# Attention and a mixture of experts on one core: small loads, W2's copy, the norms' buffers and the row loads take other places

**Trace summary.** One profiled execution on the slowest core, in us unless ns is written; L12 is line 12 of the kernel. 1 busy time (PEld: TensorE's weight loads), 2 busy tenths in 40 slices (PEclk: granted clock), 3 DMA queues, 4 the chain that ended last, 5 costly groups with the idle time before them and its releaser, 6 DMA issues.

```text
span 639.1 us, 11460 instructions
## 1 busy us (share of the span) xinstructions
PE 565.0 (88%) x3982; PEld 227.1 (36%) x3982; DVE 234.8 (37%) x663; ACT 545.1 (85%) x597; POOL 228.8 (36%) x252
## 2 busy tenths in 40 slices
PE   3888389863699999979999999999997979999995
PEld 2642024210234344343444443434334334443321
DVE  5740786830233333212232222322232562222383
ACT  6879188854499999999999999999999969999994
POOL 2571047777777730047312221122103234342000
PEclk9978589878699999959999999999995989999998
DMA  6367941276454665434444435444333545351221
GB/s 162 123 199 218 412 157 51 76 185 180 102 119 99 144 149 114 101 90 119 102 129 112 138 79 143 102 119 117 91 120 103 137 136 162 110 158 55 77 73 40
DMA packets 101557, 81.54 MB, mean 128 GB/s; under 512 B 54083, under 2 KB 92502, under 8 KB 100694
## 3 DMA queue, kind: packets, MB, share of 16 engines
q1 hardware_dynamic: 94838, 71.26, 41.3%
q0 software_dynamic: 6656, 9.48, 4.5%
HBM read 57.03 MB, written 28.39 MB: 134 GB/s over the span
## 4 chain that ended last, share of the span: by engine, by line
PE 67%; DVE 8%; issue 7%; ACT 7%; DMA 6%; SPq 3%; POOL 2%; ACTq 0%; DVEq 0%
PE bank_v L1350 32%; PE pair L1298 15%; PE bank_f L1399 9%; PE bank_f L1390 8%; ACT exps L800 6%; DMA p_dram<-o_ring 2%; PE bank_f L1367 1%; DMA bo_bc<-in_L_attn_bo 1%; POOL o_ring L668 1%; DMA p_dram<-w_ring 1%; PE bank_f L1363 1%; DMA rows_in_sb<-o_dram 1%; DMA rows_in_sb<-in_L_attn_bv 1%; PE bank_f L1374 1%; DVE rows_in_sb L837 1%
## 5 line engine op out<-in xcount | busy, mean ns | idle before, releaser
L800 ACT ACTIVATE exps<-pair 128x1024 f32<-128x1024 f32 x512 | 489.7, 1051 | 75.2 <-PE pair L1298 57.2
L1350 PE MATMUL bank_v<-exps,v_tok 128*32 128x512 f32 x2048 | 285.5, 631 | 15.9 <-DVE o_turned L1103 15.0
L695 POOL DMA_INDIRECT o_dram<-o_ring,slot_place x80 | 77.1, 964 | 260.3 <-DVE o_ring L1154 259.7
L1298 PE MATMUL pair<-q_ring,k_ring 26*128 26x512 f32 x1024 | 153.1, 516 | 3.7 <-ACT exps L800 1.8
L1298 PEld LDWEIGHTS pair<-q_ring,k_ring 26*128 26x128 f32 x1024 | 60.6, 188 | 99.0 <-ACT exps L800 53.4
L680 POOL DMA_INDIRECT z_dram<-pre,dest_i x64 | 63.3, 989 | 55.0 <-DVE place_i L1058 35.8
L1399 PE MATMUL bank_f<-w_ring,pre 128*128 128x128 f32 x320 | 63.0, 325 | 13.6 <-ACT pre L776 5.5
L1399 PEld LDWEIGHTS bank_f<-w_ring,pre 128*128 128x128 f32 x320 | 46.6, 210 | 76.0 <-issue 42.4
L1390 PEld LDWEIGHTS bank_f<-zT,w_ring 128*128 128x128 f32 x320 | 42.5, 193 | 84.4 <-DVE pre L1145 43.4
L1390 PE MATMUL bank_f<-zT,w_ring 128*128 128x128 f32 x320 | 57.7, 304 | 16.2 <-issue 16.2
L1145 DVE TENSOR_TENSOR pre<-bank_f,w_ring 128x256 f32<-128x256 f32 x80 | 33.9, 423 | 104.0 <-PE bank_f L1390 102.2
(11 more groups left out here) (156 smaller groups left out, 269.5 us busy)
## 6 DMA issues: line engine op xcount, KB each, us to landing
w_ring<-w_dram SPq DMA_DIRECT2D x80, 192.0 KB
w_ring<-w_dram SPq DMA_DIRECT2D x80, 129.0 KB
q_ring<-p_dram SPq DMA_DIRECT2D x64, 104.0 KB
k_ring<-p_dram SPq DMA_DIRECT2D x64, 96.0 KB
z_dram<-s_tok SPq DMA_DIRECT2D x4, 1280.0 KB, 13.1
z_ring<-z_dram SPq DMA_DIRECT2D x80, 64.0 KB
rows_in_sb<-o_dram SPq DMA_DIRECT2D x16, 256.0 KB, 3.0
p_dram<-z_ring SPq DMA_DIRECT2D x12, 256.0 KB, 3.1
```

Source lines behind the costliest of these rows:

```text
L695: pool.indirect_dma_start(o_dram[:, :], bass.IndirectOffsetOnAxis(slot_place[:, h, 4 * k + i:4 * k + i + 1].bitcast(U32), 0), o_ring[:, q ...
L800: nc.scalar.activation(exps[:, g % ES, 2 * half:2 * half + 2, :], pair[(2 * g + half) % 3][:, :, :], ACT.Exp, scale=SCALE).then_inc(exp_do ...
L1298: ins = nc.tensor.matmul(pair[h % 3][:, j % 2, :], k_ring[32 * j:32 * j + KROWS, n % 2, kt * P:(kt + 1) * P], q_ring[32 * j:32 * j + KROWS ...
L1350: ins = nc.tensor.matmul(bank_v[32 * j:32 * j + 32, :], v_tok[:, (n // HG) * KT + kt, first:first + 32], exps[:, g % ES, j, :], start=(kt ...
```

**Timings so far.**

- time, median of 3: 642.05 us (638.78 to 642.69)
- profiled execution: 640.8 us, span 639.1 us
- PE busy: 565.0 us (88%)
- ScalarE (ACT) busy: 545.1 us (85%)
- VectorE (DVE) busy: 234.8 us (37%)
- GpSimd (POOL) busy: 228.8 us (36%)
- exponentials of the loop (L800): 489.7 us busy, 512 of 1051 ns; idle before them 75.2 us, 57.2 of it put down to PE's scores (L1298)
- DMA: 81.54 MB moved

**Reference program.**

```python
xn = _layernorm(x)
# attention branch
p = (einsum('bsd,ed->bse', xn, Wv) + bv)          # q = k = v = p, 16 heads of 8
attn = softmax(einsum('bhqd,bhkd->bhqk', q, k) / sqrt(8))
s = einsum('bsd,ed->bse', einsum('bhqk,bhkd->bhqd', attn, v), Wo) + bo
# expert branch
z = _layernorm(xn) * ln_g + ln_b
probs = softmax(einsum('bth,he->bte', z, rW) + rb)
topv, topi = top_k(probs, 2)                      # w: topv, normalised to sum 1
hid = gelu(einsum('bth,ehf->btef', z, W1) + b1)   # E = 8, f = 256
outs = einsum('btef,efh->bteh', hid, W2) + b2
g = silu(xn + sum_e(outs * w))
return x + s * g
```

**Modification.** The loads of the router's bias rb and of the output bias bo are issued behind those of x in the prologue. The copies of W2 and b2 into w2_dram and the clearing of the places are issued in step 10 and no longer in step 38. The six later blocks of norms get a buffer each (in z_ring, o_ring and m_blk), with one semaphore for their stores; the first z load waits for all of these stores. The row loads of a step are issued ahead of a head's loads, and the combining begins one step later after them. The timetable moves: routing of the first half, norms and the expert work two steps ahead, the b1 sums to steps 13 to 16, the scaling of W1 to steps 17 to 22, and the copies of the hi rows from step 14 to 16.

```diff
--- before.py
+++ after.py
@@ -84,23 +84,24 @@
 W2W = FC * D + D
 
 
-RANK_AT = ((6, 6, 7, 7, 8, 8), (17, 18, 19, 20, 22, 23))
-COUNT_AT = (11, 24)
-ASSIGN_AT = ((11, 12, 12, 13, 14), (25, 26, 27, 28, 30))
-SCALE_Z_AT = ((9, 10, 10, 11), (18, 20, 22, 23))
-EXP_AT = (14, 21)
-WEIGH_AT = ((15, 15, 16), (31, 32, 33))
-BIAS_AT = 22
-COPY_HI_AT = 14
+RANK_AT = ((4, 4, 5, 5, 6, 6), (17, 18, 19, 20, 22, 23))
+COUNT_AT = (9, 24)
+ASSIGN_AT = ((9, 10, 10, 11, 12), (25, 26, 27, 28, 30))
+SCALE_Z_AT = ((7, 8, 8, 9), (18, 20, 22, 23))
+EXP_AT = (12, 21)
+WEIGH_AT = ((13, 13, 14), (31, 32, 33))
+BIAS_AT = 13
+COPY_HI_AT = 16
+KEEP_W2_AT = 10
 BIAS_COLS = 4
-NORM_AT = 27
+NORM_AT = 25
 ZERO_AT = 8
-SCALE_W1_AT = (27, 28, 29, 30)
-SCATTER_AT = (15, 36)
-MOE_AT = 41
+SCALE_W1_AT = (17, 18, 20, 22)
+SCATTER_AT = (13, 34)
+MOE_AT = 39
 MOE_STEP = 1.19
 LOAD_LAG = 5
-PLACE_AT = (59, 82)
+PLACE_AT = (57, 80)
 BURST = 6
 SILU_TILES = 4
 SILUS = NT // SILU_TILES
@@ -173,7 +174,7 @@
 
 USES, AT, ORDER, GELU_AT, LOAD_AT = timetable()
 TURN_Z_AT = [AT["up", q, 0] - 1 for q in range(HALVES * QUADS)]
-COMBINE_AT = [[g + 2 + i * 3 // 4 for i in range(HT)] for g in LOAD_AT]
+COMBINE_AT = [[g + 3 + i * 3 // 4 for i in range(HT)] for g in LOAD_AT]
 SILU_AT = [COMBINE_AT[c * SILU_TILES // HT][c * SILU_TILES % HT + SILU_TILES - 1] + 2 for c in range(SILUS)]
 GATE_AT = [g + 1 for g in SILU_AT]
 Y_AT = {n: max(GATE_AT[n * UT // SILU_TILES] + 1 + n * UT % SILU_TILES, US * (n + 1) + 6) for n in range(NU)}
@@ -327,7 +328,8 @@
         n2_copied = sem("n2_copied")
         parts_ready = sem("parts_ready")
         parts_stored = [sem(f"parts_stored{i}") for i in range(2)]
-        m_kept = [sem(f"m_kept{i}") for i in range(3)]
+        m_kept = sem("m_kept")
+        later_kept = sem("later_kept")
         m_row_ready = sem("m_row_ready")
         m_zeroed = sem("m_zeroed")
         m2_ready = sem("m2_ready")
@@ -386,6 +388,10 @@
         exact_hi = sem("exact_hi")
         exact_split = sem("exact_split")
 
+        def later_norms(g):
+
+            return (p_hi, p_lo, m_blk)[(g - EARLY) // 2][0:H, g % 2:g % 2 + 1, :]
+
         x_v = x.rearrange("b s d -> (b s) d").rearrange("(t p) d -> p t d", p=P)
         out_rows = out.rearrange("b s d -> (b s) d")
 
@@ -417,6 +423,8 @@
             sp.dma_start(rw_sb[:, :], rW).then_inc(small_in, 16)
             for c in range(3, len(X_CHUNKS)):
                 load_x(c)
+            sp.dma_start(rb_bc[:, :], rb.rearrange("(a d) -> a d", a=1).broadcast_to([P, E])).then_inc(bias_in, 16)
+            sp.dma_start(bo_bc[:, :], bo.rearrange("(a d) -> a d", a=1).broadcast_to([P, D])).then_inc(bias_in, 16)
             sp.wait_ge(zeros_ready, 1)
             for i in range(2):
                 sp.dma_start(p_dram[:, M_ROW + 1, i * N // 2:(i + 1) * N // 2],
@@ -463,8 +471,7 @@
                     sp.wait_ge(pv_done, (n - 1) * US)
                 if n == HG:
                     sp.wait_ge(hi_copied, 32)
-                    for i in range(2):
-                        sp.wait_ge(m_kept[1 + i], (NB - EARLY) // 2 * 16)
+                    sp.wait_ge(later_kept, (NB - EARLY) * 16)
                 load_keys(n)
                 load_queries(n)
 
@@ -478,18 +485,16 @@
                 if g == EARLY:
                     for e in range(EARLY):
                         sp.wait_ge(n2_copied, e + 1)
-                        sp.dma_start(p_dram[:, M_ROW, e * BLK:(e + 1) * BLK], m_blk[:, e, :]).then_inc(m_kept[0], 16)
+                        sp.dma_start(p_dram[:, M_ROW, e * BLK:(e + 1) * BLK], m_blk[:, e, :]).then_inc(m_kept, 16)
                     for e in range(EARLY):
                         sp.wait_ge(parts_stored[e], stored(e))
                     sp.wait_ge(ring_cleared, 1)
                     load_keys(0)
-                    sp.wait_ge(m_kept[0], 16 * EARLY)
+                    sp.wait_ge(m_kept, 16 * EARLY)
                     sp.wait_ge(m_zeroed, 32)
                     load_queries(0)
             load_unit(1)
-            sp.dma_start(rb_bc[:, :], rb.rearrange("(a d) -> a d", a=1).broadcast_to([P, E])).then_inc(bias_in, 16)
             sp.dma_start(w1_stage, W1.rearrange("e h f -> h e f")).then_inc(w1_staged, 16)
-            sp.dma_start(bo_bc[:, :], bo.rearrange("(a d) -> a d", a=1).broadcast_to([P, D])).then_inc(bias_in, 16)
             zero_z(0)
             for i in range(2):
                 sp.wait_ge(parts_stored[i], stored(NB - 2 + i))
@@ -500,7 +505,7 @@
             def store_norms(g):
 
                 sp.wait_ge(bank_f_read, written("norm", g))
-                sp.dma_start(p_dram[:, bass.ds(m_row, 1), g * BLK:(g + 1) * BLK], m_blk[:, g % 2:g % 2 + 1, :]).then_inc(m_kept[1 + g % 2], 16)
+                sp.dma_start(p_dram[:, bass.ds(m_row, 1), g * BLK:(g + 1) * BLK], later_norms(g)).then_inc(later_kept, 16)
 
             sp.wait_ge(m2_ready, 1)
             m2_bits = sp.value_load(m2[0:1, 0:1].bitcast(I32))
@@ -550,6 +555,8 @@
             def load_z(q):
 
                 h, k = divmod(q, QUADS)
+                if q == 0:
+                    sp.wait_ge(later_kept, (NB - EARLY) * 16)
                 if k == 0:
                     sp.wait_ge(scattered[h], HT * 2 * 16)
                 if q >= 2:
@@ -587,6 +594,10 @@
 
             for g in range(STEPS + 1):
                 n, k = divmod(g, US)
+                for h in range(HALVES):
+                    for i in range(0, HT, LOAD_TILES):
+                        if g == LOAD_AT[h] + i * 3 // 4:
+                            load_rows(h, i)
                 if k == VLAG and 1 <= n < NU - 1:
                     load_unit(n + 1)
                 if g == COPY_HI_AT:
@@ -602,15 +613,12 @@
                         store_norms(e)
                 if g == ZERO_AT:
                     zero_z(1)
-                if g == SCATTER_AT[1] + 2:
+                if g == KEEP_W2_AT:
                     keep_w2()
                     clear_places()
                 for h in range(HALVES):
                     if g == PLACE_AT[h] + 23:
                         load_places(h)
-                    for i in range(0, HT, LOAD_TILES):
-                        if g == LOAD_AT[h] + i * 3 // 4:
-                            load_rows(h, i)
                 for q in range(HALVES * QUADS):
                     if g == (TURN_Z_AT[q - 2] + 1 if q >= 2 else MOE_AT - 3):
                         load_z(q)
@@ -1126,11 +1134,11 @@
                     ins = nc.vector.tensor_tensor(b1p[:, some], bank_f[:, 0:BIAS_COLS], cols[:, some], ALU.add)
                 elif what == "norm":
                     g = arg[0]
-                    if g < EARLY + 2:
-                        dve.wait_ge(m_kept[0], 16 * EARLY)
-                    else:
-                        dve.wait_ge(m_kept[1 + g % 2], (g - EARLY) // 2 * 16)
-                    ins = nc.vector.tensor_scalar(m_blk[:, g % 2, :].bitcast(F32R), bank_f[0:H, :], -1.0, None, ALU.mult)
+                    if g == EARLY:
+                        dve.wait_ge(m_kept, 16 * EARLY)
+                        for i in range(2):
+                            dve.wait_ge(parts_stored[i], stored(NB - 2 + i))
+                    ins = nc.vector.tensor_scalar(later_norms(g).rearrange("h a n -> h (a n)").bitcast(F32R), bank_f[0:H, :], -1.0, None, ALU.mult)
                 elif what == "count":
                     ins = nc.vector.tensor_copy(counts, bank_f[:, 0:2 * HT * E].rearrange(
                         "p (a t e) -> p a t e", a=2, e=E))
```

**Outcome.** Change in run time: -4.7%.

| | before | after |
|---|---|---|
| time, median | 641.65 us (638.78 to 642.69, 4 runs) | 610.62 us (609.41 to 613.62, 4 runs) |
| ratio | | 0.953, 95% interval 0.948 to 0.958 |
| span of the profiled execution | 639.1 us | 607.7 us |
| exponentials of the loop: busy | 489.7 us | 489.0 us |
| exponentials of the loop: idle before them | 75.2 us | 44.6 us |

The change makes the kernel faster by 31 us. The exponentials take as long as before. Their idle time fell by 30.6 us, and that is nearly all of the 31.4 us by which the span became shorter.

A forecast was written before the change was run, and what follows sets the result against it. ScalarE's exponentials were taken to bound the attention loop, with PE nearly full beside them. Gains of 14 + 7 + 14 + 3 = 38 us from 642 us gave about 604 us, range 595 to 617.

The forecast's parts named there:

- The bias load: At the eighth step, VectorE's 16.55 us wait for the output bias causes ScalarE's 12.76 us gap; moving the load gains 14 us.
- The b1 sums among VectorE's routing work: At steps 13 to 16, bias sums, assignment and weighing meet; PE may wait for VectorE, perhaps 1 us.
- The norms' wait: At the fifth block of norms, own buffers remove ScalarE's 6.00 us gap and about 1 of slow matmuls: 7 us.
- The z load: Moving W2's and b2's 10.8 us of issues from ahead of the first z load gains 14 us; about 3 stays.
- In step 10 the queue is idle, so these issues cost nothing: Claim that issuing W2's and b2's copies in step 10 costs no time.
- The rows: VectorE's 3.69 us wait for rows behind a head's loads goes; PE sees perhaps 3 us of it.
- The fear on the other side: Crowded DMA delivers second or third unit's keys, or scatter's zeros, tens of microseconds late: 650 us; chance of slower 0.02.

**Why the prediction was right, and which steps of it missed.**

The prediction was 604 us with a range of 595 to 617 us; measured were 610.62 us, 31 us less than before where 38 were forecast. The main cause of the gain is that ScalarE, whose exponentials bound the loop, stands still for 30.6 us less (75.2 us before, 44.6 us after). It comes from four waits on loads and stores that stood behind others in SyncE's one queue. Their worth is read as the lead: how much earlier than in the kernel before ScalarE starts the first exponential of the same step of the loop. The lead grew by 14.6, 7.5, 8.0 and 5.6 us at the four places, and the moved b1 sums cost 3.5 us net.

1. **The bias load: right.** The forecast said that VectorE's wait of 16.55 us for the output bias was the whole cause of the gap at the eighth step, worth 14 us. The lead in the trace at step 14 is 14.64 us, and the kernel before with the two bias loads alone moved is 13.7 us faster (629.0 against 642.72 us), with its other two gaps still there, at 7.01 us (6.00 us before) and 15.94 us (15.95 us). The profiled run of that kernel was its longest, 633.13 us, and lost about 6 us of the lead again further on.

2. **The b1 sums among VectorE's routing work: the wait right, the clock behind it left out.** The forecast named a wait of PE for VectorE of perhaps 1 us, without taking it off its sum, and put nothing for the clock. The wait was 1.07 us. The lead fell by 8.5 us from step 14 to step 18, and got 5.0 us back by step 30, where the kernel before has these sums and a few waits of its own, so the move cost 3.5 us net. What the wait does not explain, the clock does: behind it, from 72 to 88 us, the granted clock was 0.50, the level of 1.2 GHz, with each group of eight value matmuls at 1.94 us instead of 1.07 us. With the sums in steps 16 to 20, behind VectorE's assigning and weighing, PE did not wait, the clock stayed at 1.00 and the loop was 7.3 us further at step 18; it is one profiled execution, and the whole time of that kernel (608.57 us) does not differ clearly from the changed one's. What starts the fall stays open. The four traces with a wait of 1.07 to 1.32 us among the sums have the long fall, and that one without it has none, with three sums in three steps. But with the sums in their old steps 22 to 26 the clock fell as well, to 0.79 from 88 to 96 us, behind two sums between which PE never stood still; the kernel before shows the same at 112 us. So the matmuls of one column can go ahead of a fall without any wait, and no run had the wait without them. The Trainium skill, "TensorE: Matmul & The Clock Gate", section "Part 1: The HAM clock gate", names two states of the array's clock, 1.2 and 2.4 GHz; the levels 0.50 and 1.00 of the stretches here agree.

3. **The norms' wait: the size right, the remedy not the one that worked; that the term came true was luck.** The forecast said that buffers of their own take the 6.00 us gap at the fifth block of norms away, worth 7 us. The lead grew by 7.5 us there (steps 30 to 36). But with the norms back in two shared buffers the kernel took 612.15 us, ratio 0.954 against 0.953, and the fifth block had no wait. What had made it wait was the store two blocks before. VectorE had that block ready at 124.1 us, but the queue first waited for the last scaling of W1; the store was issued at 127.18 us, 1.2 us behind the 1024 KB store of the scaled W1, and landed 7.25 us later by the chain of waits. With W1 scaled in the steps 17 to 22 that store goes out at 95.77 us, and the norms' stores land in 1.9 us as the median. That W1's store is the part that did it is argued from these rows and from the buffers' being without effect; it was not moved alone. Nor are the buffers without use in every timetable: with the scaling of W1 back in steps 27 to 30 the sixth block was written at 112.14 us, 1.05 us after the fourth block's store was issued behind W1's. Two shared buffers would have made it wait for that store to land, and no norm store whose landing is known took under 1.6 us. The Trainium skill, "DMA: Bandwidth & Descriptors", section "Two DMAs through the same engine are not ordered", says that descriptors in one queue of one DMA engine start in order; the late landing behind the large store agrees.

4. **The z load: the mechanism right, what stays of the gap mis-sized.** The forecast said that the copies of W2 and b2 hold the queue for 10.8 us ahead of the first z load, and that 3 us of gap would stay; it counted 14 us of gain. With copies and clearing put back in their old place the gap is 19.93 us instead of 7.72 us, so they are worth 12.2 us as a gap, and 13.4 us in time (624.02 against 610.62 us; 12 us by the ratios to before). But 7.72 us stayed. What was mis-sized is the queue's own work ahead of the z load. Behind the last norm store (115.88 us) it issues four W1 loads, eight loads of keys and queries, and four more W1 loads, and waits for nothing from 117 us on; the z load goes out at 129.52 us and VectorE can use it 4.0 us later. That is 13.6 us of queue where the timetable leaves three steps of about 1.84 us. In the kernel before the keys and queries had gone out ahead of the last two norm stores; they are bound to a step of the attention, which did not move, while norms, W1 loads and z load moved two steps ahead. Their 3.3 us of issues are most of the 4.0 us by which the gap with the copies is longer in the new timetable (19.93 us) than in the old one (15.95 us). With the first z load issued at 122.96 us, right behind the first four W1 loads, the gap was gone and the kernel took 604.36 us (601.40 to 605.83), ratio 0.939 against 0.953.

5. **"In step 10 the queue is idle, so these issues cost nothing": half right.** They cost no time, but the queue was not free. The two issues of W2's copy held it for 15.84 us, and the copies, the clearing and what follows lasted until 86.76 us, when the third unit's loads came. These are used only at step 32, at 113 us, and with the copies put back late the lead at step 20 was the same (7.26 against 7.27 us), so the loop did not see it.

6. **The rows: right, a little small.** VectorE's wait of 3.69 us is gone, and the lead grew by 5.6 us from step 198 to 204 (3 were forecast). Whether the order in the queue or the combining one step later did it was not tried.

The fear on the other side, keys or zeros delivered tens of microseconds late by crowded DMA, did not come true. The DMA engines were full from 60 to 72 us, but no exponential waited for the keys of the second or third unit. The zeros were the last that GpSimd's first scatter waited for, yet it began at 71.43 us, 1.5 us after VectorE had the places ready, and the first half was scattered by 113 us, well ahead of the z load at 129.52 us.

The terms that missed: the sums cost 3.5 us net (8.5 us, 5.0 of them coming back by step 30) where the sum had nothing, and the z load gave 8.0 us (the lead from step 36 to 44) where 14 were expected. The rows gave 2.6 us more than forecast, the bias load and the norms 0.6 and 0.5 us more. Another 1.3 us of lead went between the steps 44 and 198, and no run looks for their cause. The time lay inside the range because these misses stayed small beside its width of 22 us, and partly made up for each other.

**What to carry to other kernels.**

Work placed by a timetable has two clocks, its steps and the queue that serves it: count the issues that stand ahead of a load and compare their time with the steps that the timetable leaves (here 13.6 us against three steps of 1.84 us). Before a wait on a buffer is cured with another buffer, look at what was issued just ahead of the transfer that frees it; in this timetable six buffers of their own brought nothing once the 1024 KB store had gone out earlier. And a wait of one microsecond of PE can stand ahead of a loss of several where the granted clock falls behind it: read the clock of the stretch, not only the wait.

**What the runs showed of the hardware that was not expected.**

- In the changed kernel the granted clock was 0.50 for 16 us, from 72 to 88 us, although PE's matmuls fill 15.73 of these 16 us in the profile and its only idle time ahead was 1.07 us. All profiles with the four sums in steps 13 to 16 show it (0.50 to 0.53), the one with them in steps 16 to 20 does not. Three profiles with the sums in steps 22 to 26 show a shorter fall behind two sums without any idle time of PE between them.
- Issuing a copy can hold the queue for long when the DMA engines are full: the two issues of W2's copy took 15.84 us at 60 us, when the engines' share was 1.01, and 2.59 us at 129 us in the kernel with the copy late.
- A program's executions differ: the kernel with the sums in steps 16 to 20 took 605.05, 605.30, 611.84 and 612.30 us. A local gain of 7 us seen in one trace was not seen in the medians.
